# Output projection of a graph-attention kernel: two-pass fp32 products against three fp32r products of high and low parts

## The chip, the core and the metric

The kernel runs on one core of a Trainium2 chip. One core has TensorE (PE, matrix products; its weight loads are listed as PEld), VectorE (DVE), ScalarE (ACT), GpSimd (POOL) and SyncE (SP, which here only issues DMAs). The metric is the device time of one launch in microseconds; lower is better.

## What is computed

For each of 16 graphs x (512 nodes, 256 features), with one 0/1 matrix adj for all:

```python
q, k, v = x @ Wq.T + bq, x @ Wk.T + bk, x @ Wv.T + bv      # 8 heads of 32
scores = einsum('bhqd,bhkd->bhqk', q, k) / sqrt(32);  scores[adj == 0] = -inf
out = softmax(scores) @ v                                   # the heads, side by side: (512, 256)
x = layernorm(x + (out @ Wo.T + bo))                        # the output projection
h = x @ W                                                   # (512, 128)
e = leaky_relu(h @ a[0] + (h @ a[1]).T, 0.2) - 1e9 * (1 - adj)
x = layernorm(x + concat([softmax(e) @ h, h]))
```

## The kernel before, in words

One iteration handles one graph b and is cut into 16 steps u (`for u in range(U)`), one for each pair of a head and a half of the query rows (two tiles of 128 queries, s = 0 and 1). All steps of graphs 2 to 14 are one hardware loop; graphs 0, 1 and 15 and a closing part (`last_layer1`) are written out. In step u each engine has fixed work:

- PE turns the two normalised tiles of step u (L389, four 128x128 transposes each into `pt_bank`), and makes the two score tiles of step u+4 (L382, one product of 512 columns each, into `s_bank`). After every fourth step (u = 0, 4, 8, 12) comes `pv` (L405): 16 fp32 products of 32 columns of weights into `o_bank`, the heads' outputs of four heads for 256 queries.
- DVE masks the score tiles of step u+3 and takes their row minimum (L901), takes a reciprocal of two sums (L907), and in even steps copies the second turned tile (L913).
- ACT copies the first turned tile (L690), in odd steps the second too (L694), and takes the two exponentials of step u+3 (L683, with a sum). After a `pv` it copies `o_bank` to `ot` (L722, `ot_copy`).
- POOL multiplies the probabilities of step u+1 by the reciprocal (L1216).

`pt_bank` and `s_bank` are single, so PE can't turn step u+1 before the copies of step u, and can't make the next scores before DVE's mask has read the last. Engines meet through semaphores alone.

Everything else is side work, and belongs to the graph before (output projection of its second half, layer norms, the whole second layer) or after (projections to q, k, v). A table for each engine (`pe_place`, `act_place`, `dve_place`, `pool_place`) gives each piece a place (step, position in the step); `beside(u, n)` runs what stands at that place, and the numbers in the table are the whole schedule. Position 0 is ahead of the step's first work, 2 behind the transposes on PE, 3 behind a `pv` on PE (behind `ot_copy` on ACT), 4 late in the step.

Two kinds of products exist. q, k and v use `three_products` (L355 to L357) on fp32r tiles: high times high, high times low, low times high, where the high part is written as fp32r by ACT and the low part (value minus high part) by DVE. The output projection (L414, `out_projection(half, i)`) uses plain fp32 on `ot` and `wo`: for a tile of 128 nodes two products of 256 columns, and each stands in the trace as two MATMUL records. Four tiles a graph: two (`half` 0) late in the graph's own iteration, two (`half` 1) early in the next.

Of the kernel before, what the change touches and what calls it, by code (L numbers as in the profile page):

```python
# [19 lines left out]
F32 = mybir.dt.float32  # L20
# [13 lines left out]
def gat_kernel(nc, x, adj, Wq, bq, Wk, bk, Wv, bv, Wo, bo, W1, a1, out):  # L34
# [23 lines left out]
    with ExitStack() as ctx:  # L58
# [13 lines left out]
        wo = sb("wo", [P, C, D])  # L72
# [27 lines left out]
        ot = sb("ot", [P, C, N])  # L100
# [89 lines left out]
        ot_done = sem("ot_done")  # L190
# [155 lines left out]
        def _(pe):  # L346
# [46 lines left out]
            def pv(quad, b):  # L393
# [7 lines left out]
                wait(pe, ot_done, quads_before)  # L401
# [110 lines left out]
            }  # L512

            def last_layer1(c):

                pv(U // G - 1, c)
                wait(pe, ot_done, 4 * c + 4)
# [45 lines left out]
            def iteration(b, has_next, has_main, has_prev, has_late):  # L563
# [5 lines left out]
                def beside(*at):  # L569
                    if not has_prev and at == pe_place["mask_t0"]:  # L570
                        mask_transposed(0)
# [4 lines left out]
                    if has_prev and at == pe_place["wo_half1_tile0"]:  # L576
                        wait(pe, ot_done, 4 * c + 4)
                        wait(pe, y_done, 2 * c + 1)
                        out_projection(1, 0)
                    if has_prev and at == pe_place["wo_half1_tile1"]:  # L580
# [5 lines left out]
                    if has_late and at == pe_place["pv1_half1"]:  # L586
                        pv1(1, m2)
                    if has_prev and at == pe_place["x1_half1"]:
# [3 lines left out]
                    if has_prev and at == pe_place["h"]:  # L592
                        wait(pe, x1t_copied, 2 * c + 2)
                        wait(pe, y_done, 2 * c + 2)
                        layer1_h()
                    if has_next and at == pe_place["x_tile0"]:
# [9 lines left out]
                    if has_prev and at == pe_place["node0"]:  # L606
                        wait(pe, h_copied, 2 * c + 2)
                        node_broadcast(0, m2)
# [749 lines left out]
```

## Time and profile before

| | us |
|---|---|
| median of 3 runs | 854.77 (853.55 to 855.63) |
| the profiled execution | 851.87 |
| its span in the trace | 850.0 |
| busy PE / DVE / ACT / POOL | 824.5 / 711.2 / 719.2 / 635.3 |

Busy time is the union of an engine's instructions. PE's instructions overlap in the trace: each MATMUL is shown until its last column has passed the array, while the next has already started. What one costs in a row is therefore read from the distance of two starts, not from its length. The same holds in a smaller way for ACT (a copy of 0.58 us is followed by the next instruction after 0.46 us) and DVE.

### The profile page before, as it was taken

The numbers are of one execution on the slowest core, as the hardware profiler recorded it, in microseconds if no ns is written. First come the engines' busy times: TensorE is split into PE (matmuls) and PEld (weight loads), VectorE is DVE, ScalarE is ACT, GpSimd is POOL, SyncE is SP. The second block draws the span as 40 slices with busy tenths as digits, with TensorE's granted clock in tenths as the row PEclk, the third lists the DMA queues.
The fourth block names the chain that finished last, engine by engine and source line by source line (L and its number), as shares of the span: only waits on it lengthen the run. The fifth ranks groups of instructions, "written<-read, shape, count | busy, mean of one in ns | idle before, by whom it ended". The sixth has DMA issues, their size and how long they took to land. (4 is left out here: it accounts for less than half of the span.)

```text
span 850.0 us, 24983 instructions
## 1 busy us (share of the span) xinstructions
PE 824.5 (97%) x6856; PEld 674.2 (79%) x6856; DVE 711.2 (84%) x2306; ACT 719.2 (85%) x1717; POOL 635.3 (75%) x860
## 2 busy tenths in 40 slices
PE   7899999999999999999999999999999999999975
PEld 5677888887888888788887888878788888878755
DVE  5777888889888898888989888888988889888855
ACT  4998888898988888898988889889888988889934
POOL 3647496886969779596877969688696977869864
PEclk9999999999999999999999999999999999999998
DMA  7324241423414143241424324142341414333101
GB/s 227 96 57 95 64 104 48 129 81 96 111 49 113 51 120 90 83 102 59 114 62 111 99 73 101 53 119 74 99 111 50 114 46 127 83 89 97 39 2 50
DMA packets 60895, 74.13 MB, mean 87 GB/s; under 512 B 15936, under 2 KB 33984, under 8 KB 60864
## 3 DMA queue, kind: packets, MB, share of 16 engines
q1 hardware_dynamic: 55904, 68.73, 30.3%
q10 hardware_dynamic: 4704, 4.49, 2.0%
q0 software_dynamic: 256, 0.52, 0.2%
q8 instruction: 15, 0.25, 0.1%
q14 instruction: 16, 0.13, 0.1%
HBM read 14.94 MB, written 8.42 MB: 27 GB/s over the span
## 5 line engine op out<-in xcount | busy, mean ns | idle before, releaser
L1216 POOL TENSOR_SCALAR probs<-probs,rden 128x512 f32<-128x512 f32 x512 | 349.1, 698 | 159.8 <-DVE rden L907 159.6
L901 DVE CUSTOM_DVE_ANT_0 probs<-s_bank,mask 128x512 f32<-128x512 f32 x512 | 337.0, 685 | 78.7 <-PE s_bank L382 69.9
L683 ACT ACTIVATE probs<-probs,row_min 128x512 f32<-128x512 f32 x512 | 371.8, 727 | 9.5 <-DVE row_min L901 9.2
L389 PE MATMUL pt_bank<-ident,probs 128*128 128x128 f32 x2048 | 269.6, 273 | 1.6 <-POOL probs L1216 0.6
L389 PEld LDWEIGHTS pt_bank<-ident,probs 128*128 128x128 f32 x2048 | 236.7, 140 | 40.7 <-issue 9.7
L382 PE MATMUL s_bank<-k_stack,q_stack 96*128 96x512 f32 x512 | 195.4, 446 | 4.2 <-DVE row_min L901 2.8
L690 ACT COPY pt<-pt_bank 128x512 f32<-128x512 f32 x256 | 149.8, 585 | 29.8 <-PE pt_bank L389 29.1
L405 PE MATMUL o_bank<-pt,v_cur 128*32 128x256 f32 x2048 | 123.8, 382 | 0.7 <-ACT pt L690 0.7
L382 PEld LDWEIGHTS s_bank<-k_stack,q_stack 96*128 96x128 f32 x512 | 87.6, 189 | 34.4 <-issue 17.2
L683 ACT ACTIVATION_READ_ACCUMULATOR probs<-probs,row_min 128x1 f32 x512 | 100.1, 195 | 0.0
L405 PEld LDWEIGHTS o_bank<-pt,v_cur 128*32 128x32 f32 x2048 | 60.2, 109 | 44.3 <-issue 10.6
L1248 POOL TENSOR_TENSOR edge<-edge,shift_rows 128x512 f32<-128x512 f32 x60 | 93.3, 1572 | 0.0
L913 DVE COPY pt<-pt_bank 128x512 f32<-128x512 f32 x128 | 87.6, 684 | 2.1 <-PE pt_bank L389 2.1
L694 ACT COPY pt<-pt_bank 128x512 f32<-128x512 f32 x128 | 73.7, 576 | 0.0
L414 PE MATMUL m<-wo,ot 128*128 128x256 f32 x256 | 65.6, 380 | 1.2 <-ACT ot L722 1.2
L458 PE MATMUL m<-h,edge 128*128 128x129 f32 x480 | 59.1, 276 | 0.0
L722 ACT COPY ot<-o_bank 128x256 f32<-128x256 f32 x64 | 23.5, 368 | 41.4 <-PE o_bank L405 41.4
L458 PEld LDWEIGHTS m<-h,edge 128*128 128x128 f32 x480 | 55.9, 192 | 1.5 <-issue 0.2
L355 PE MATMUL m<-xt_hi,qkv_hi 128*128 128x512 f32 x128 | 54.9, 429 | 1.3 <-DVE xt_lo L881 0.5
L1221 POOL TENSOR_TENSOR rstd<-variance,neg_half 128x2 f32<-128x2 f32 (+1 forms) x66 | 46.0, 696 | 12.9 <-DVE neg_mean L929 6.0
L356 PE MATMUL m<-xt_lo,qkv_hi 128*128 128x512 f32 x128 | 50.6, 396 | 0.0
L357 PE MATMUL m<-xt_hi,qkv_lo 128*128 128x512 f32 x128 | 50.5, 395 | 0.0
(114 smaller groups left out, 1213.0 us busy)
## 6 DMA issues: line engine op xcount, KB each, us to landing
q_stack<-q_hi SPq DMA_DIRECT2D x252, 64.0 KB, 2.0
k_stack<-k_hi SPq DMA_DIRECT2D x248, 64.0 KB, 2.0
x_in<-in_x_dram SPq DMA_DIRECT2D x16, 512.0 KB, 3.6
q_stack<-q_lo SPq DMA_DIRECT2D x128, 64.0 KB, 2.0
k_stack<-k_lo SPq DMA_DIRECT2D x124, 64.0 KB, 2.0
out_dram<-z SPq DMA_DIRECT2D x15, 512.0 KB, 3.4
shift_rows<-shift_scratch ACTq DMA_DIRECT2D x15, 256.0 KB, 3.5
probs<-in_adj_dram SPq DMA_DIRECT2D x1, 1024.0 KB, 7.3
```

Of the source, the lines that this page charges most:

```text
L382: nc.tensor.matmul(s_bank[:, s, :], q_stack[:, head, q_tile], k_stack[:, head, :], start=True, stop=True).then_inc(scores_done, 1)
L389: mm = nc.tensor.transpose(pt_bank[:, s, kt, :], probs[:, u % RING, s, kt * P:(kt + 1) * P], ident[:, :])
L405: mm = nc.tensor.matmul(o_bank[j * DH:(j + 1) * DH, 0:HALF], v_cur[:, kt, head * DH:(head + 1) * DH], pt[:, G * (quad % 2) + j, kt, :], st ...
L414: mm = nc.tensor.matmul(m0[:, i * D:(i + 1) * D], ot[:, c, rows], wo[:, c, :], start=(c == 0), stop=(c == C - 1))
L458: mm = nc.tensor.matmul(bank[:, i * (O1 + 1):(i + 1) * (O1 + 1)], edge[:, kt, (2 * half + i) * P:(2 * half + i + 1) * P], h[:, kt, F:F + O ...
L683: nc.scalar.activation(p, p, ACT.Exp, bias=row_min[:, u % RING, s:s + 1], scale=-1.0, accum_out=den[:, u % RING, s:s + 1]).then_inc(exp_do ...
L690: nc.scalar.copy(pt[:, u % (2 * G), :, 0:P], pt_bank[:, 0, :, :]).then_inc(pt0_done, 1)
L694: nc.scalar.copy(pt[:, u % (2 * G), :, P:HALF], pt_bank[:, 1, :, :]).then_inc(pt1_done, 1)
L901: nc.vector.tensor_tensor_reduce(probs[:, u % RING, s, :], s_bank[:, s, :], mask0[:, 2 * place(u)[1] + s, :], 1.0, TOP, ALU.add, ALU.min, ...
L913: nc.vector.tensor_copy(pt[:, u % (2 * G), :, P:HALF], pt_bank[:, 1, :, :]).then_inc(pt1_done, 1)
L1216: nc.gpsimd.tensor_scalar(p, p, rden[:, u % RING, s:s + 1], 1.0, ALU.mult, ALU.mult).then_inc(normed, 1)
L1248: nc.gpsimd.tensor_tensor(e, e, shift_view, ALU.add).then_inc(shift_added, 1)
```

## The change

The output projection becomes `three_products` on fp32r tiles. ACT's copy of `o_bank` writes the high part (`ot_high`), and a new DVE instruction `ot_low` writes `o_bank` minus the high part; it stands at the end of DVE's steps 0, 4, 8 and 12 and waits for ACT's copy. `pv` and the output projection wait for `ot_lo_done` where they waited for `ot_done`. The weights get a low part too, once, ahead of the first iteration.

```diff
-        wo = sb("wo", [P, C, D])
+        wo_hi = sb("wo_hi", [P, C, D], F32R)
+        wo_lo = sb("wo_lo", [P, C, D], F32R)
-        ot = sb("ot", [P, C, N])
+        ot_hi = sb("ot_hi", [P, C, N], F32R)
+        ot_lo = sb("ot_lo", [P, C, N], F32R)
...
-                wait(pe, ot_done, quads_before)
+                wait(pe, ot_lo_done, quads_before)
...
-                    mm = nc.tensor.matmul(m0[:, i * D:(i + 1) * D], ot[:, c, rows], wo[:, c, :],
-                                          start=(c == 0), stop=(c == C - 1))
+                    mm = three_products(m0[:, i * D:(i + 1) * D], ot_hi[:, c, rows], ot_lo[:, c, rows],
+                                        wo_hi[:, c, :], wo_lo[:, c, :], c == 0, c == C - 1)
...
-            pe.wait_ge(w_hi_done, 4)
+            pe.wait_ge(w_lo_done, 4)
...
+            def ot_low(b, quad):
+                group, half = divmod(quad, C)
+                wait(dve, ot_hi_done, (U // G) * b + quad + 1)
+                cols = slice(half * HALF, (half + 1) * HALF)
+                nc.vector.tensor_tensor(ot_lo[:, group, cols], o_bank[:, 0:HALF], ot_hi[:, group, cols].bitcast(F32),
+                                        ALU.subtract).then_inc(ot_lo_done, 1)
...
+            dve.wait_ge(w_hi_done, 4)
+            nc.vector.tensor_tensor(wo_lo[:, :, :].rearrange("p c d -> p (c d)"), wo_turned,
+                                    wo_hi[:, :, :].bitcast(F32).rearrange("p c d -> p (c d)"), ALU.subtract
+                                    ).then_inc(w_lo_done, 1)
...
+                    if has_main and u % G == 0 and u > 0:
+                        ot_low(b, u // G - 1)
+                    if has_prev and u == 0:
+                        ot_low(c, U // G - 1)
```

The four tables get other numbers too. One line of PE's:

```diff
-                "mask_t0": (0, 2), "pv1_half0": (0, 4), "wo_half1_tile0": (1, 3), "wo_half1_tile1": (2, 3),
+                "pv1_half0": (1, 0), "wo_half1_tile0": (1, 3), "mask_t0": (1, 4), "wo_half1_tile1": (2, 0),
```

What the tables do is seen in the order of the instructions. The loop body's PE, steps 6 to 8, before. L350 turns the two tiles of the next graph's x, L436 spreads a column of h, L355 begins the next graph's q:

```order
L389 MATMUL pt_bank<-ident,probs 128x128 x8
L237 ISA
L237 REGISTER_ALU
L350 MATMUL m<-ident,x_in 128x128 x8
L237 ISA
L382 MATMUL s_bank<-k_stack,q_stack 128x512
L436 MATMUL m<-ident,h 128x128 x4
L237 REGISTER_ALU
L382 MATMUL s_bank<-k_stack,q_stack 128x512
L389 MATMUL pt_bank<-ident,probs 128x128 x8
L237 REGISTER_ALU
L355 MATMUL m<-xt_hi,qkv_hi 128x512
```

The same engine now, steps 7 and 8 (the lines are three further down: L353 turns x, L385 scores, L392 turns probabilities, L408 is `pv`, L358 begins q):

```order
L353 MATMUL m<-ident,x_in 128x128 x4
L240 REGISTER_ALU
L385 MATMUL s_bank<-k_stack,q_stack 128x512
L240 REGISTER_ALU
L385 MATMUL s_bank<-k_stack,q_stack 128x512
L353 MATMUL m<-ident,x_in 128x128 x4
L392 MATMUL pt_bank<-ident,probs 128x128 x8
L240 ISA
L408 MATMUL o_bank<-pt,v_cur 32x256 x16
L240 ISA
L358 MATMUL m<-xt_hi,qkv_hi 128x512
```

x is turned one step later, and one transpose pair of probabilities and a `pv` now stand between it and q. q and k moved from step 7 to step 8.

The loop body's PE around the first half's output projection, steps 13 and 14, before:

```order
L414 MATMUL m<-wo,ot 128x256 x2
L237 ISA
L382 MATMUL s_bank<-k_stack,q_stack 128x512
L237 REGISTER_ALU
L382 MATMUL s_bank<-k_stack,q_stack 128x512
L414 MATMUL m<-wo,ot 128x256 x2
L389 MATMUL pt_bank<-ident,probs 128x128 x8
```

And now, steps 14 and 15:

```order
L358 MATMUL m<-wo_hi,ot_hi 128x256
L359 MATMUL m<-wo_lo,ot_hi 128x256
L360 MATMUL m<-wo_hi,ot_lo 128x256
L358 MATMUL m<-wo_hi,ot_hi 128x256
L359 MATMUL m<-wo_lo,ot_hi 128x256
L360 MATMUL m<-wo_hi,ot_lo 128x256
L240 ISA
L385 MATMUL s_bank<-k_stack,q_stack 128x512
L240 REGISTER_ALU
L385 MATMUL s_bank<-k_stack,q_stack 128x512
L392 MATMUL pt_bank<-ident,probs 128x128 x8
```

Two products a tile became six, and both tiles stand one step later. The loop body's DVE at the end of step 12, before (L913 copies a turned tile, L907 is the reciprocal, L960 a piece of the second layer, L893 adds a bias to v, L901 the mask):

```order
L913 COPY pt<-pt_bank 128x4x128
L907 RECIPROCAL rden<-den 128x2
L960 SCALAR_TENSOR_TENSOR edge<-m,h,mask_t 128x512
L893 TENSOR_TENSOR v_new<-m,bias_v 128x512
L243 ISA
L901 ISA probs,row_min<-s_bank,mask 128x512
```

And now (L970 is the piece of the second layer, L916 the copy, L922 is `ot_low`, L889 the low part of k, L904 the mask):

```order
L970 SCALAR_TENSOR_TENSOR edge<-m,h,mask_t 128x512 x2
L916 COPY pt<-pt_bank 128x4x128
L240 REGISTER_ALU
L922 TENSOR_TENSOR ot_lo<-o_bank,ot_hi 128x256
L240 REGISTER_ALU
L889 SCALAR_TENSOR_TENSOR k_lo<-m,bias_k,k_hi 128x512
L910 RECIPROCAL rden<-den 128x2
L246 ISA
L904 ISA probs,row_min<-s_bank,mask 128x512
```

`ot_low` stands between the copy and the next step, and the next mask of scores is queued behind it.

## Rows read from the trace of the kernel before

**Rows 1.** The page: busy us (share of the span) and instructions of each engine.

```profile
PE 824.5 (97%) x6856; PEld 674.2 (79%) x6856; DVE 711.2 (84%) x2306; ACT 719.2 (85%) x1717; POOL 635.3 (75%) x860
```

**Rows 2.** Busy by stretch, two loop iterations: PE, PEld, DVE, ACT, POOL, clock, DMA share, GB/s.

```profile
411.50:461.90 50.40, 50.34 (x429) 41.44 (x425) 43.90 (x143) 44.27 (x106) 39.66 (x54) 1.00 0.33 89
461.90:512.20 50.30, 50.24 (x428) 41.39 (x424) 43.82 (x143) 44.26 (x106) 39.57 (x54) 1.00 0.33 89
```

**Rows 3.** Timeline of PE (start us, us, ...): h's products, graphs 8 and 9.

```profile
437.44 2.00 PE L430 MATMUL m<-w,x1t 128*128 128x134 f32 x16
...
487.78 1.43 PE L430 MATMUL m<-w,x1t 128*128 128x134 f32 x11
```

**Rows 4.** Timeline of PE: one tile of the output projection, and what follows.

```profile
414.32 1.03 PE L414 MATMUL m<-wo,ot 128*128 128x256 f32 x4
415.18 1.04 PE L389 MATMUL pt_bank<-ident,probs 128*128 128x128 f32 x8
```

**Rows 5.** Timeline of PE: half of v in three products of 256 columns, then scores.

```profile
457.26 0.28 PE L356 MATMUL m<-qkv_lo,xt_hi 128*128 128x256 f32 x1
...
458.58 0.63 PE L382 MATMUL s_bank<-k_stack,q_stack 96*128 96x512 f32 x2
459.05 1.04 PE L389 MATMUL pt_bank<-ident,probs 128*128 128x128 f32 x8
```

**Rows 6.** Timeline of PE: ahead of the half of v in step 15.

```profile
416.55 1.17 PE L389 MATMUL pt_bank<-ident,probs 128*128 128x128 f32 x8
...
417.69 0.28 PE L356 MATMUL m<-qkv_lo,xt_hi 128*128 128x256 f32 x1
```

**Rows 7.** Timeline of PE, then of DVE: ahead of the products of q.

```profile
442.49 1.04 PE L389 MATMUL pt_bank<-ident,probs 128*128 128x128 f32 x8
443.58 0.50 PE L355 MATMUL m<-xt_hi,qkv_hi 128*128 128x512 f32 x1
443.92 0.40 PE L356 MATMUL m<-xt_lo,qkv_hi 128*128 128x512 f32 x1
...
442.24 1.29 DVE L881 TENSOR_TENSOR xt_lo<-m,xt_hi 128x512 fp32r<-128x512 f32 x2 [0.46 <-ACT xt_hi L670]
```

**Rows 8.** Timeline, PE and DVE and ACT: a `pv` and what waits for it.

```profile
433.74 1.93 PE L405 MATMUL o_bank<-pt,v_cur 128*32 128x256 f32 x32
...
436.69 0.69 DVE L901 CUSTOM_DVE_ANT_0 probs<-s_bank,mask 128x512 f32<-128x512 f32 x1 [0.89 <-PE s_bank L382]
...
435.74 0.37 ACT L722 COPY ot<-o_bank 128x256 f32<-128x256 f32 x1 [0.91 <-PE o_bank L405]
```

**Rows 9.** Timeline of ACT: copies and an exponential back to back, and h's copy.

```profile
437.50 0.58 ACT L690 COPY pt<-pt_bank 128x512 f32<-128x512 f32 x1
437.96 0.73 ACT L683 ACTIVATE probs<-probs,row_min 128x512 f32<-128x512 f32 x1
...
438.68 0.58 ACT L694 COPY pt<-pt_bank 128x512 f32<-128x512 f32 x1
...
439.86 0.49 ACT L735 COPY h<-m 128x402 f32<-128x402 f32 x1
```

**Rows 10.** Timeline, all engines: ahead of the first iteration.

```profile
23.27 1.28 DVE L893 TENSOR_TENSOR v_new<-m,bias_v 128x512 f32<-128x512 f32 x2
...
23.75 1.04 PE L389 MATMUL pt_bank<-ident,probs 128*128 128x128 f32 x8
...
24.55 0.67 DVE L901 CUSTOM_DVE_ANT_0 probs<-s_bank,mask 128x512 f32<-128x512 f32 x1
```

**Rows 11.** Timeline of PE: the second of two turned masks in a row, graph 0.

```profile
42.83 0.66 PE L452 MATMUL m<-ident,edge 128*128 128x128 f32 x4 [0.68 <-ACT mask_t L704]
```

**Rows 12.** Timeline, all engines: the closing part's output projection.

```profile
817.68 0.35 ACT L722 COPY ot<-o_bank 128x256 f32<-128x256 f32 x1
...
818.09 1.99 PE L414 MATMUL m<-wo,ot 128*128 128x256 f32 x8 [1.20 <-ACT ot L722]
...
822.11 0.61 DVE L981 SCALAR_TENSOR_TENSOR z<-m,rden,x 128x128 f32<-128x128 f32 x2
```

More of the change, by code:

```diff
@@ L189, in gat_kernel @@
         pv_done = sem("pv_done")
-        ot_done = sem("ot_done")
+        ot_hi_done = sem("ot_hi_done")
+        ot_lo_done = sem("ot_lo_done")
         wo_done = sem("wo_done")
@@ L516, in last_layer1 @@
                 pv(U // G - 1, c)
-                wait(pe, ot_done, 4 * c + 4)
+                wait(pe, ot_lo_done, 4 * c + 4)
                 wait(pe, y_done, 2 * c + 1)
@@ L576, in beside @@
                     if has_prev and at == pe_place["wo_half1_tile0"]:
-                        wait(pe, ot_done, 4 * c + 4)
+                        wait(pe, ot_lo_done, 4 * c + 4)
                         wait(pe, y_done, 2 * c + 1)
                         out_projection(1, 0)
+                    if not has_prev and at == pe_place["mask_t0"]:
+                        mask_transposed(0)
                     if has_prev and at == pe_place["wo_half1_tile1"]:
@@ L587, in beside @@
                         pv1(1, m2)
+                    if not has_prev and at == pe_place["mask_t1"]:
+                        mask_transposed(1)
                     if has_prev and at == pe_place["x1_half1"]:
@@ L595, in beside @@
                         layer1_h()
+                    if not has_prev and at == pe_place["mask_t2"]:
+                        mask_transposed(2)
+                    if has_prev and at == pe_place["node0"]:
+                        wait(pe, h_copied, 2 * c + 2)
+                        node_broadcast(0, m2)
                     if has_next and at == pe_place["x_tile0"]:
@@ L617, in beside @@
                         qk_tile(1, 0, m1)
+                    if has_next and at == pe_place["q1"]:
+                        wait(pe, qk_lo_done, 4 * a + 1)
+                        qk_tile(0, 1, m0)
                     if has_prev and at == pe_place["node1"]:
@@ L620, in beside @@
                         node_broadcast(1, m2)
-                    if has_next and at == pe_place["q1"]:
-                        wait(pe, qk_lo_done, 4 * a + 1)
-                        qk_tile(0, 1, m0)
                     if has_next and at == pe_place["k1"]:
@@ L629, in beside @@
                         v_half(0, m0)
+                    if not has_prev and at == pe_place["mask_t3"]:
+                        mask_transposed(3)
                     if has_main and at == pe_place["wo_half0_tile0"]:
-                        wait(pe, ot_done, 4 * b + 3)
+                        wait(pe, ot_lo_done, 4 * b + 3)
                         if has_next:
@@ L639, in beside @@
                         v_half(1, m1)
-                    if not has_prev and at == pe_place["mask_t3"]:
-                        mask_transposed(3)
                 for u in range(U):
@@ L817, in beside @@
                         mask_copy(0)
+                    if not has_prev and at == act_place["mask_t1"]:
+                        mask_copy(1)
                     if has_prev and at == act_place["x1t0"]:
@@ L827, in beside @@
                         x_hi(a, 1, m1)
-                    if not has_prev and at == act_place["mask_t1"]:
-                        mask_copy(1)
+                    if not has_prev and at == act_place["mask_t2"]:
+                        mask_copy(2)
+                    if has_prev and at == act_place["row_out"]:
+                        shift_row_out(c)
                     if has_next and at == act_place["q0"]:
@@ L849, in beside @@
                         edge_power(c, 1)
+                    if not has_prev and at == act_place["mask_t3"]:
+                        mask_copy(3)
                     if has_prev and at == act_place["exp2"]:
@@ L1144, in beside @@
                         shift_low(c)
+                    if has_prev and at == dve_place["shift_row"]:
+                        shift_row(c)
                     if has_next and at == dve_place["q0"]:
@@ L1166, in beside @@
                         row_stats(b, 0)
-                    if has_prev and at == dve_place["bend3"]:
-                        bend(c, 3)
                     if has_next and at == dve_place["v1"]:
```

70 lines of the change are left out of this document (28 added, 42 removed), and 36 rows, old and new, of tables (act_place, dve_place, pe_place, pool_place).

## The prediction, made before the changed kernel was run

> **What bounds the kernel now.** I read the page's busy times first, then the busy time of two loop iterations, then the timeline of PE, and of DVE and ACT at the places where PE has a hole. PE is busy 97% of the span, the others 75 to 85% [rows 1]. Inside an iteration PE is busy 50.34 of 50.40 us at full clock (the column shows 1.00, that is 2.4 GHz), DVE and ACT about 44, POOL under 40 [rows 2]. One piece of work recurs after 487.78 - 437.44 = 50.34 us [rows 3]: that is the period, and graphs 1 to 14 cost it or a little less. But a MATMUL is shown until its last column has left the array, so short holes don't show as idle time. They show in the distance of starts. Eight transposes of 128 columns cost 8 x 0.109 = 0.87 us (the 1.04 us shown are 7 x 0.109 and the length of the last, 0.27). Ahead of q they start at 442.49 and so make room at 443.36; q's second product starts at 443.92, and at 0.23 us for a product of 512 columns its first could have begun at 443.69: PE waited 0.33 us there, for the low part of x (DVE wrote the two from 442.24 to 443.53 [rows 7]). In step 15 the transposes' 416.55 + 0.87 = 417.42 stands against 417.69 - 0.12 = 417.57: 0.15 us [rows 6]. So of 50.34 us at least 49 are work that PE must do; a lighter product on PE is worth nearly its full length, as long as the other engines' 6 us of room an iteration hold.
>
> **The product.** One tile of the projection now takes 415.18 - 414.32 = 0.86 us [rows 4]. Three products of high and low parts with 256 columns are in the trace for v: from the second of twelve to the scores 458.58 - 457.26 = 1.32 us for 11, 0.12 each [rows 5]. Six make 0.72. A tile saves 0.14, and there are 64. Two of them (first half of graph 15) stand in an iteration where nothing is left to make PE late, and I count them at nothing: 62 x 0.14 = 8.7 us. I take the rows of v because shape, types and alternation of weights are the same. Bounds: for a loss the six would have to cost over 0.143 each, and none of the eleven does; the saving is not above 0.22 a tile, with the price per pass of the fp32 product (0.86 / 8 = 0.108) for each of the six: 0.65 a tile, 13.3 us in all.
>
> The Trainium skill counts passes: in "FP8 and Floating Point Precision", section "TensorE Precision Notes", a true fp32 product goes through the array four times, as the products of high and low halves with each other. By that rule three passes in place of four would save a quarter, 13 us instead of 8.7; rows 5 show 0.12 instead of 0.108 for a pass of fp32r, and the sum keeps to the rows.
>
> **What it adds to DVE.** Four `ot_low` an iteration. The trace has no such subtraction of 256 columns. The same kind of instruction with 512 columns takes 1.28 / 2 = 0.64 [rows 10], one with 128 takes 0.61 / 2 = 0.31 [rows 12]; a third of the way up gives 0.4, and the two are the bounds. 4 x 0.4 = 1.6 us on an engine with 6.4 us of room: costs nothing by amount. By place: `ot_low` waits for ACT's copy, and DVE's next mask is queued behind it; behind that mask wait PE's next scores and ACT's exponential. Now: the `pv` started at 433.74 and ended at 435.67, ACT began its copy at 435.74, and DVE stood idle 0.89 us until 436.69, when the scores behind `pv` came [rows 8]. A consumer of ACT's copy starts 818.09 - 817.68 = 0.41 after the copy's start [rows 12]. So `ot_low` starts 0.07 + 0.41 = 0.5 after the `pv`, and ends at 0.9; the mask takes 0.61, with 0.1 for the signal: 1.6 us. PE does in that time two scores (0.47 [rows 5]), eight transposes (0.87) and, by the new table, at least one piece of side work ahead of the next scores (both a half of pv1 and a tile of the projection in step 1, h in 5, half of q in 9, half of v in 13; the shortest, q, is 6 x 0.23 = 1.4): 2.7 us or more. Cover 1.1 us; the cost is nothing, and if the cover were gone it would be the excess, four times an iteration. Much of `ot_low` fills idle time that DVE has there anyway. The new waits on `ot_lo_done` have no price in the loop: the next `pv` comes four steps later, the projection's first tile two steps after its third quarter, and in step 1 pv1 and the transposes (2.7 us) stand between.
>
> **What is moved.** (a) The hole ahead of q. Between the last turned x and q stand now scores, a node transpose and eight transposes (1.8 us); in the changed order it is eight transposes and a `pv` (0.87 + 2.0 = 2.9 us). The chain is ACT's copy of x (0.46 as the copies of rows 9), DVE's two subtractions (1.29 [rows 7]) and signals, some 2.1. The hole goes: -0.33 an iteration. (b) Steps 6 and 7 become short on PE, 1.34 + 0.44 = 1.8 us each (transposes and scores, one side transpose; before, 2.7 and 4.1). ACT needs 0.46 + 2 x 0.72 = 1.9 in step 6 and half a microsecond more in 7 [rows 9], and starts step 6 late, since it takes h (two copies, 0.49 and a shorter one, some 0.55 together) and an exponential (0.72) only after PE's products at the end of step 5, about 1.0 us into PE's step 6. Then a copy, two exponentials, a copy, one exponential and the second copy follow (3.6): 4.6 us, and a signal. PE asks for that copy, to turn the second tile of step 8, after 1.8 + 1.8 + 0.44 + 0.44 = 4.5. A new wait of 0.2 us, with bounds 0 and 0.6 (the latter if ACT is another exponential's half late). (c) The hole of step 15 stays. Together -0.13 an iteration, times 14: -1.8. All other moves on ACT, DVE, POOL keep their instructions and cost nothing where the room above covers them; POOL now has two of its long additions in a row ahead of its work for step 14, with 10 us of room in an iteration [rows 2].
>
> **The two ends.** Ahead of the first iteration DVE is the late one: two additions and the next mask are back to back at 23.27 and 24.55, and PE turns its first tile at 23.75 [rows 10]. The low part of wo (0.6 us, 512 columns) is put between them and PE now waits for it: +0.6. In graph 0 the masks turned two in a row cost 0.68 us of waiting [rows 11]; they are apart now: -0.7. At the close the projection waits for one more engine: 0.4 for `ot_low` and a signal, +0.5; the copy ahead of it stays behind ACT's last exponential of the edges, as before.
>
> **Sum.** -8.7 - 1.8 + 0.6 - 0.7 + 0.5 = -10.1 us against the profiled execution (851.87, span 850.0): 841.8. The median of the runs is 2.9 above that execution, so I put the time at 854.8 - 10.1 = 844.7, and round down to 844.3, as small unseen holes (x's transposes, pv1) are more likely to close than to grow while DVE and ACT have room. The period would fall to 49.65.
>
> **Rivals.**
> 1. More is saved: the wait of (b) doesn't come and the holes all close (0.48 x 14 = 6.7 in place of 1.8), or a pass costs 0.108 (13.3 in place of 8.7). -15 us either way: 839.8. For it: PE's holes are small and the tables differ at nearly every place. Against: steps 6 and 7 are shorter than ACT's. Chance 0.16.
> 2. Less is saved: ACT or DVE come late in the short steps 6, 7 and 10, PE waits 0.4 us more in every iteration than I count: -10.1 + 5.6 = -4.5, 850.3. For it: ACT has 44.3 us in a period of 49.7, and now unevenly against PE. Chance 0.10.
> 3. Slower: the cover behind `pv` is not there, because ACT reaches its copy late (side copies of x1 and the row's DMA stand ahead of it in steps 4 and 8), `ot_low` holds the mask, and PE's scores wait the length of `ot_low` four times an iteration: 4 x 0.4 - 0.56 - 0.13 = +0.9, times 15 = +13.6: 868. It decides when ACT's copy starts more than 1.1 us after the end of `pv`; in rows 8 it starts 0.07 after. Chance 0.08.
> 4. No change: waits of the size of the gain, 0.6 an iteration, as in 2 but worse: 854.8. Chance 0.04.
>
> **How the numbers follow.** Forecast 0.62 (its own range 841 to 848, from (b)'s bounds and the ends), the rivals 0.16, 0.10, 0.08, 0.04. The range 837 to 851 leaves out slower, no change and the far end of the first. Faster by over 0.2% (1.7 us, about what runs of this kernel can tell): 0.62 + 0.16 + 0.10 = 0.88; within 0.04; slower 0.08.
>
> **What would show it.** In the changed profile: h's products recur after 49.6 to 49.7 us; six MATMULs of 256 columns in 0.72; q's first product right behind `pv`; a hole of about 0.2 between the two turned tiles of step 8; `ot_low` 0.4 long, DVE busy 45.5 of a period; PE's scores of steps 1, 5, 9 and 13 not waiting for row_min. A period above 50, or idle time of PE put down to DVE's mask behind an `ot_low`, would make the prediction wrong; so would a distance of 0.14 between the six products.

## The result

The changed kernel takes 849.72 us (median of 6 runs, 848.83 to 851.36) against 853.45 us of the kernel before (852.97 to 855.63) in the same rounds: a ratio of 0.9952, interval [0.9937, 0.9967]. That is 3.7 us less, and the interval is clear of the 0.2% below which the prediction would have called it no change. Forecast were 10.1 us less than the 854.8 then known, rounded down to 844.3. The direction holds, the size does not: more than half of the expected gain is missing. The profiled executions differ by 2.35: 851.87 before, 849.52 after; spans 850.0 and 847.6. They are not an even pair: the mean granted clock was 0.997 in the profile before and 0.992 in the one after, while over all launches the medians are 0.996 (73 launches beside the experiments, 0.991 to 0.998) and 0.994. So the pair of profiles shows less of the gain than the launches do, and the clock, which in these two profiles was halved at the two ends alone, is likely part of that.

The page after, busy time and instructions of each engine, to be laid beside [rows 1]:

```profile
PE 819.3 (97%) x6984; PEld 677.7 (80%) x6984; DVE 740.3 (87%) x2371; ACT 716.8 (85%) x1717; POOL 636.2 (75%) x860
```

Busy time by stretch of the changed kernel: one loop iteration, which answers to [rows 2], and four stretches of the two ends that are needed further down (columns: PE, PEld, DVE, ACT, POOL, granted clock, DMA share, GB/s).

```profile
410.30:460.20 49.90, 49.84 (x440) 41.49 (x432) 45.54 (x147) 44.06 (x108) 39.71 (x54) 1.00 0.33 89
...
21.00:25.60 4.60, 2.34 (x8) 1.14 (x9) 4.48 (x14) 3.30 (x9) 1.55 (x3) 1.00 0.46 118
25.60:29.00 3.40, 3.40 (x17) 3.10 (x16) 2.88 (x11) 2.41 (x6) 3.40 (x5) 0.50 0.41 100
...
818.00:824.30 6.30, 3.87 (x31) 3.24 (x29) 5.40 (x23) 0.97 (x2) 2.37 (x5) 1.00 0.00 0
824.30:831.10 6.80, 5.52 (x23) 4.72 (x24) 0.48 (x4) 2.07 (x4) 4.00 (x7) 0.50 0.21 72
```

DVE went from 43.9 to 45.5 of an iteration, as worked out ahead. PE is still shown busy nearly all the time, so the saving has to be read from the distance of starts. The timeline of PE after: h's products of graphs 8 and 9 (their line is now L433).

```profile
437.25 2.00 PE L433 MATMUL m<-w,x1t 128*128 128x134 f32 x16
...
487.12 2.00 PE L433 MATMUL m<-w,x1t 128*128 128x134 f32 x16
```

487.12 - 437.25 = 49.87 us, where [rows 3] give 50.34 and the forecast was 49.65. For the whole program I take the distance from the first scores of one graph to those of the next, in the same way. The first number is the iteration of graph 0, the last one the tail, from graph 15's first scores to the end of the span:

```
                      g0     g1     g2     g3     g4 to g14    tail
before               43.56  48.24  50.39  50.36  50.35        86.08
after                44.42  47.94  49.72  51.50  49.87        87.99
difference           +0.86  -0.30  -0.67  +1.14  -0.48 x 11   +1.91
forecast             -0.4   -0.7   -0.7   -0.7   -0.69 x 11   -0.1
```

The forecast's -10.1 is spread here as its sum has it: two tiles of 0.14 in graph 0 beside the +0.6 and -0.7, two of graph 14 and two of graph 15 in the tail beside the +0.5. The differences add up to -2.3, which is the difference of the spans. Against the forecast the loop misses 0.21 in each of eleven iterations (2.3 us), graph 1 0.4, graph 3 1.8, the start 1.2 and the tail 2.0: together the 7.7 us that are missing in the profiled execution. So there are four questions: what the loop gives back, what happened once in graph 3, and what happened at each end.

### The profile page after: what moved, and what is told of

It reads as the page before. It is cut to its first block and busy times, and to the rows that moved or that the text cites. A ratio compares the mean times of both kernels' runs of the same rounds, so it can differ in the third digit from the quotient of the medians.

```text
span 847.6 us, 25356 instructions
## 1 busy us (share of the span) xinstructions
PE 819.3 (97%) x6984; PEld 677.7 (80%) x6984; DVE 740.3 (87%) x2371; ACT 716.8 (85%) x1717; POOL 636.2 (75%) x860
## 5 line engine op out<-in xcount | busy, mean ns | idle before, releaser
L904 DVE CUSTOM_DVE_ANT_0 probs<-s_bank,mask 128x512 f32<-128x512 f32 x512 | 335.5, 684 | 40.1 <-PE s_bank L385 33.8
L392 PE MATMUL pt_bank<-ident,probs 128*128 128x128 f32 x2048 | 271.8, 274 | 6.0 <-ACT pt L693 2.2
L392 PEld LDWEIGHTS pt_bank<-ident,probs 128*128 128x128 f32 x2048 | 236.0, 141 | 37.6 <-issue 12.8
L385 PE MATMUL s_bank<-k_stack,q_stack 96*128 96x512 f32 x512 | 196.4, 443 | 4.8 <-DVE row_min L904 2.4
L408 PE MATMUL o_bank<-pt,v_cur 128*32 128x256 f32 x2048 | 123.8, 382 | 0.1
L385 PEld LDWEIGHTS s_bank<-k_stack,q_stack 96*128 96x128 f32 x512 | 90.5, 189 | 39.0 <-issue 17.9
L408 PEld LDWEIGHTS o_bank<-pt,v_cur 128*32 128x32 f32 x2048 | 60.2, 109 | 43.6 <-issue 10.8
L916 DVE COPY pt<-pt_bank 128x512 f32<-128x512 f32 x128 | 87.6, 684 | 3.0 <-PE pt_bank L392 2.6
L358 PE MATMUL m<-xt_hi,qkv_hi 128*128 128x512 f32 x128 | 54.9, 429 | 0.5 <-DVE xt_lo L884 0.5
L1250 POOL TENSOR_SCALAR x<-y,neg_mean,rstd 128x256 f32<-128x256 f32 x64 | 35.0, 553 | 14.8 <-DVE z L991 11.2
L910 DVE RECIPROCAL rden<-den 128x2 f32<-128x2 f32 x256 | 40.2, 157 | 4.8 <-issue 4.2
```

Of the source, the lines that this page charges most:

```text
L358: nc.tensor.matmul(dst, hi_w, hi_x, start=first, stop=False)
L385: nc.tensor.matmul(s_bank[:, s, :], q_stack[:, head, q_tile], k_stack[:, head, :], start=True, stop=True).then_inc(scores_done, 1)
L392: mm = nc.tensor.transpose(pt_bank[:, s, kt, :], probs[:, u % RING, s, kt * P:(kt + 1) * P], ident[:, :])
L408: mm = nc.tensor.matmul(o_bank[j * DH:(j + 1) * DH, 0:HALF], v_cur[:, kt, head * DH:(head + 1) * DH], pt[:, G * (quad % 2) + j, kt, :], st ...
L904: nc.vector.tensor_tensor_reduce(probs[:, u % RING, s, :], s_bank[:, s, :], mask0[:, 2 * place(u)[1] + s, :], 1.0, TOP, ALU.add, ALU.min, ...
L916: nc.vector.tensor_copy(pt[:, u % (2 * G), :, P:HALF], pt_bank[:, 1, :, :]).then_inc(pt1_done, 1)
```

## The experiments

Two theories stood at first. One: the product saves what was worked out, and the new places give part of it back through new short waits. The other: `ot_low` in DVE's queue costs it, by its length or by its wait for ACT's copy. To tell them apart, the two halves of the change were run alone. What each experiment gives in the table's terms (start, steady loop, tail) is the quantity to compare, as single launches of the kernel before ranged from 850.4 to 856.3 us.

**Experiment 1: the new product on the old places.** Everything of the diff except the four tables.

```diff
-                wait(pe, ot_done, quads_before)
+                wait(pe, ot_lo_done, quads_before)
...
+                    if has_main and u % G == 0 and u > 0:
+                        ot_low(b, u // G - 1)
```

> The three products with ot_low, in the places of the kernel before. Theory 1 (the product gives its 0.14 us a tile everywhere, and the new places give and take nothing together): the period falls from 50.35 by 4 x 0.144 = 0.58 to 49.78, the first iteration grows by about 0.9 as in the changed kernel, and the time is 853.5 - 14.5 x 0.57 + 0.9 + 0.5 = 846.6, some 3 us below the changed kernel. Rival (the old places can't hide ot_low, the new ones were needed for it): a period above 50.0 with PE waiting for row_min in the steps behind each pv, 850 or more.

Measured: 888.36 us, ratio 1.0419 [1.0397, 1.0442]. Slower by 35 us; the period is 52.34, +2.00. Here is what the forecast's third rival described. One iteration's waits of this kernel (waiting instruction, releaser: us in total, times, longest):

```profile
DVE ot_lo L922 <- ACT ot_hi L725: 3.8, 3, 1.6
```

and its timeline, DVE and PE and ACT:

```profile
426.69 0.37 ACT L725 CAST ot_hi<-o_bank 128x256 fp32r<-128x256 f32 x1 [0.90 <-PE o_bank L408]
...
427.10 0.42 DVE L922 TENSOR_TENSOR ot_lo<-o_bank,ot_hi 128x256 fp32r<-128x256 f32 x1 [1.34 <-ACT ot_hi L725]
...
428.16 0.68 DVE L896 TENSOR_TENSOR v_new<-m,bias_v 128x512 f32<-128x512 f32 x1
...
428.89 0.39 PE L358 MATMUL m<-wo_hi,ot_hi 128*128 128x256 f32 x1 [0.73 <-DVE v_new L896]
...
440.83 0.35 ACT L725 CAST ot_hi<-o_bank 128x256 fp32r<-128x256 f32 x1
...
441.21 0.42 DVE L922 TENSOR_TENSOR ot_lo<-o_bank,ot_hi 128x256 fp32r<-128x256 f32 x1 [1.65 <-ACT ot_hi L725]
```

DVE stands idle 1.34 us until the `pv` is through and ACT has copied `o_bank`; only then comes `v_new`, queued behind `ot_low`, and PE asks for `v_new` to have its bank for the first tile of the projection: 0.73 us of idle PE. At 441.21 ACT itself is late, since its copy comes behind a turned tile and an exponential; DVE waits 1.65. The instruction takes 0.42 us; the wait ahead of it is three or four times that. PE itself hardly waits for `ot_lo` in this kernel (`PE m L358`: 2.7 us, once in the whole program): the loss comes by what is queued behind it.

**Experiment 2: the new places alone.** The four tables of the changed kernel on the old product.

```diff
-                "mask_t0": (0, 2), "pv1_half0": (0, 4), "wo_half1_tile0": (1, 3), "wo_half1_tile1": (2, 3),
+                "pv1_half0": (1, 0), "wo_half1_tile0": (1, 3), "mask_t0": (1, 4), "wo_half1_tile1": (2, 0),
```

> The new places with the plain fp32 projection, no ot_low. Theory 1: the hole of 0.33 us ahead of q is gone, but holes of about 0.25 (second turned tile of step 8) and four of 0.1 came in its place, so the period is 50.35 + 0.08 = 50.43, and the first iteration is near the one before, 43.6. Time 853 to 856. Rival (the new places are good and it is ot_low and the wait for it that ate the gain): a period of 50.0 or less, 849 or less.

Measured: 855.56 us, 1.0020 [1.0006, 1.0034]. The period is 50.31, that is -0.03; the tail is 87.55, +1.5. The moves were forecast to bring 0.13. So the places gain nothing by themselves, in the loop they lose nothing either, and a good part of the longer tail is theirs. Between this kernel and the changed one lie 50.31 - 49.87 = 0.44 us an iteration, of the 0.58 by which four tiles are shorter.

**Experiments 5 to 7: length or wait, in the old places.** In experiment 5 the low part of the heads is left out, and its product uses the high part again. Experiment 6 is the same with a DVE instruction of 256 columns that waits for nobody in `ot_low`'s place. In experiment 7 `ot_low` stands behind the first mask of the next step.

```diff
-                    mm = three_products(m0[...], ot_hi[:, c, rows], ot_lo[:, c, rows],
+                    mm = three_products(m0[...], ot_hi[:, c, rows], ot_hi[:, c, rows],
```

```diff
             def ot_low(b, quad):
-                wait(dve, ot_hi_done, (U // G) * b + quad + 1)
-                nc.vector.tensor_tensor(ot_lo[...], o_bank[...], ot_hi[...], ALU.subtract)
+                nc.vector.bn_stats(junk[:, quad, :], bias_v[:, :])
```

```diff
                         mask(g + LEAD, (u + LEAD) % U, 0)
+                    if has_main and u % G == 1 and u > 1:
+                        ot_low(b, u // G - 1)
```

> Old places, six fp32r products a tile, but ot_low is left out: the product that used the heads' low part uses the high part again, and PE waits for ACT's copy alone. Theory 2 (the whole loss in the old places is DVE's new instruction and its wait): period 50.35 - 0.58 = 49.8, time about 846 (the low part of wo at the start stays). Rival (the products themselves cost more there than 0.72 a tile): 50.3 or more.

> As the kernel before it, with an instruction of DVE at ot_low's place that takes about as long (statistics of 256 columns, 0.33 us back to back) and waits for nothing. It computes nothing that is used. Theory 2 (it is the wait for ACT's copy, behind which the next reciprocal, masks and additions are queued, not the length): period within 0.3 of the kernel without it, 49.8 to 50.1. Rival (DVE has no room for 1.4 us an iteration at these places): period above 50.8, half or more of the way to 52.34.

> Old places, full three products, ot_low moved from the end of steps 0, 4, 8, 12 to behind the first mask of steps 1, 5, 9, 13. Theory 2: by then ACT's copy is done and DVE doesn't wait, so most of the loss goes: period 50.6 or less, time 860 or less. Rival (length): period stays near 52.

Measured: 853.14 us, 0.9999 [0.9987, 1.0011], period 50.14; 853.47, 1.0003 [0.9991, 1.0014], period 50.19; 859.33, 1.0073 [1.0058, 1.0087], period 50.46. The length of an instruction in `ot_low`'s place costs 0.05 us an iteration, `ot_low` with its wait 52.34 - 50.14 = 2.20, and one mask later only 0.32. What is left there is again one wait. The summary of the tile `ot_lo` over the whole program (who waited: us, times) in experiment 7:

```profile
who waited for it (us, times):
  PE m L358: 5.6, 17
```

5.6 / 17 = 0.33 us, once an iteration. The same summary in experiment 1 tells of DVE's own idle time ahead of `ot_low`:

```profile
its engine sat idle before it (us, times) until:
  ACT ot_hi L725: 66.7, 49
```

and in the changed kernel:

```profile
its engine sat idle before it (us, times) until:
  ACT ot_hi L725: 9.5, 19
```

Experiment 5 shows a second thing, and it misses both values that were expected of it (49.8 and 50.3): with the low part gone altogether, the shorter products bring 50.34 - 50.14 = 0.20 of 0.58 us in the old places. The rest goes into waits that were shorter before. In step 15 it is 0.31 us instead of 0.15, read as in [rows 6], behind the next `pv` the first scores take 0.47 us to the next start instead of 0.34, and the 0.3 ahead of q stays. That DVE and ACT, which get through their share of a step no faster than before, are what PE now meets is the likely reason; no experiment made them faster.

**Experiments 9 and 12: the same in the new places.** The edits of experiments 5 and 7 on the changed kernel, one launch each; experiment 9 leaves out the low part of the heads, as experiment 5 did.

> New places, ot_low left out, its product uses the high part again; read for the period alone. Theory 2b (in the new places ot_low costs only the 0.1 us by which the masks behind step 0 come late): 49.87 falls to 49.74, which is the 50.31 of the new places with fp32 products less 0.58. Rival (the products themselves open holes): the period stays at 49.85 or more.

> The changed kernel with ot_low behind the first mask of steps 1, 5, 9 and 13; read for the period. Theory 2 (only the wait for ACT's copy costs, and in the new places it is already covered at three of four): 49.87 changes by less than 0.15 either way. Rival (a new place must always be paid, since the projection's tile of step 1 now comes close): 50.1 or more.

Measured: 853.33 us with a period of 49.85, and 856.75 us with 50.13. Without `ot_low` the loop is as long as with it (49.87): in the new places it costs nothing, not even the 0.1 that was expected. One mask later it costs 0.27, as the rival of that expectation had it. Single times of these two say little, their starts differ by several us; the periods, alike within 0.1 us in each trace but for one iteration of 50.17 in experiment 9, are what the experiments were for.

**Experiments 3 and 4: the wait at the start.** The timeline of PE in the changed kernel, at the place of [rows 10]:

```profile
25.21 1.64 PE L392 MATMUL pt_bank<-ident,probs 128*128 128x128 f32 x8 [1.29 <-DVE wo_lo L1044]
```

PE waits 1.29 us for the low part of wo, and from 0.4 us after this tile's start it runs 3.4 us at half its clock: the stretch 25.60 to 29.00 above has 0.50 (1.2 GHz) in the clock's column. The kernel before has 1.00 (2.4 GHz) there, and its only such stretch ahead of the last microseconds is in the closing part. Its busy time by stretch:

```profile
21.00:25.00 4.00, 3.02 (x16) 2.06 (x16) 3.88 (x13) 3.89 (x10) 1.53 (x3) 1.00 0.47 122
25.00:29.00 4.00, 3.28 (x18) 1.91 (x16) 3.91 (x14) 3.74 (x10) 4.00 (x6) 1.00 0.43 104
...
830.80:834.20 3.40, 3.35 (x17) 2.96 (x17) 1.04 (x2) 2.27 (x5) 1.34 (x3) 0.50 0.27 89
```

Both kernels turn wo into a bank that isn't wanted at once, and make its low part later, in iteration 0; experiment 3 on the changed kernel, 4 on that of experiment 1.

```diff
-            pe.wait_ge(w_lo_done, 4)
...
+                    if not has_prev and at == (2, 4):
+                        wo_low()
```

> The changed kernel, with wo turned in bank m1 and its low part taken by DVE at the end of step 2 of graph 0, so that PE doesn't wait ahead of its first turned tile. Theory 1 (the 1.3 us wait there is followed by a stretch of 3.4 us at a granted clock of 0.5, and both cost): no such stretch in the first iteration, which shrinks from 44.42 to 43.5 or less, and the time falls by about 1 us to 848.7. Rival (DVE is the late engine in the first iteration, and the 0.6 us of the instruction cost the same wherever it stands): first iteration 44.2 or more, time unchanged.

> The kernel of the first experiment with wo's low part at the end of step 2 as in the third. Theory 1: both gains add, period 49.78 and first iteration 43.5, 845.6 us. Rival as in the two: 849 or more.

Measured: 850.91 us, 0.9971 [0.9958, 0.9985], and 885.91, 1.0379 [1.0356, 1.0401]. In experiment 3 PE turns its first tile at 23.79 with no wait, graph 0 takes 43.43 instead of 44.42, and graphs 1 to 3 give it back (48.33, 50.44, 51.9 instead of 47.94, 49.72, 51.5). In time no difference to the changed kernel can be measured, where 1 us less was expected. In experiment 4 graph 0 takes 43.76 instead of 45.77, and it is 2.4 us faster than experiment 1. The half clock came at 24.3 in experiment 3 although the wait was gone, and not at all at the start of experiment 4, so the wait alone does not decide it. Busy time by stretch in experiment 3:

```profile
24.30:27.70 3.40, 3.32 (x13) 2.41 (x12) 3.40 (x13) 2.23 (x7) 2.83 (x4) 0.50 0.43 106
```

**Experiment 10: nothing but the clock.** Transposes of the identity into the free `o_bank`, 3 to 14 at a place, where PE would stand idle at the start and in the closing part. They compute nothing that is used.

```diff
+            for i in range(6):
+                nc.tensor.transpose(o_bank[:, 0:P], ident[:, :], ident[:, :])
             pe.wait_ge(w_lo_done, 4)
...
                 for half, bank in ((0, m1), (1, m2)):
+                    for i in range((3, 14)[half]):
+                        nc.tensor.transpose(o_bank[:, 0:P], ident[:, :], ident[:, :])
```

> The changed kernel with idle stretches of TensorE at both ends filled by transposes of the identity into the free bank o_bank (24 and 9 at the start, 27 in the closing part). Theory 4 (the granted clock of 0.5 after PE's idle stretches costs 1 us at the start and 1.3 at the close): no half-clock stretch before 35 us and at most one of 3.4 us in the closing part, first iteration below 44, the part behind graph 15's start below 87, time 1 to 2 us below the changed kernel's 849.7. Rival (the clock is a bystander, other engines are what the ends wait for): time within 0.5 us of it, or longer by the added instructions.

Measured: 849.15 us, 0.9955 [0.9938, 0.9972]. The busy time by stretch of the two ends:

```profile
21.00:33.00 12.00, 11.29 (x81) 9.27 (x80) 10.50 (x33) 10.18 (x27) 7.53 (x11) 1.00 0.48 120
812.00:844.00 32.00, 25.45 (x223) 22.32 (x221) 19.25 (x71) 12.55 (x26) 15.27 (x22) 1.00 0.07 25
```

Both ends stay at 1.00. Graph 0 takes 43.60 instead of 44.42, the tail 85.57 instead of 87.99: 3.2 us by the parts of one profile. The time of the launches does not show them: 849.15 against 849.72 us can't be told apart, where 1 to 2 us less were expected. In the profile graph 3 took 52.21, and the first scores came 1.8 us later than in that of the changed kernel (19.3 against 17.5; they come anywhere from 17.5 to 20.7 in the profiles); whether the other launches lost their gain in the same way is open. What holds in every launch is the clock: a mean of 0.998 or 0.999 in all 20 launches of the three kernels with such fillers (10, 11, 14), 0.989 to 0.995 in the six of the changed kernel.

**Experiment 8: SyncE's queue.** In graph 3 of the changed kernel PE waits for DMAs. Its timeline, PE and then SyncE, whose rows are the issues of the copies that stack q and k for the scores:

```profile
165.39 0.73 PE L385 MATMUL s_bank<-k_stack,q_stack 96*128 96x512 f32 x2 [0.69 <-DMA k_stack<-k_hi]
...
169.54 0.72 PE L385 MATMUL s_bank<-k_stack,q_stack 96*128 96x512 f32 x2 [0.41 <-DMA k_stack<-k_hi]
...
153.43 1.35 SPq L282 DMA_DIRECT2D k_stack<-k_lo  x1
...
158.69 1.32 SPq L282 DMA_DIRECT2D k_stack<-k_hi  x1
...
454.30 0.59 SPq L282 DMA_DIRECT2D k_stack<-k_lo  x1
```

An issue takes 0.59 us, but five to nine of those in the first 170 us of a profile take 0.9 to 2.0. Six issues make one head's rows, one head after the other, and the whole row begins when q and k of the next graph are done. q and k stand a step later in the changed kernel: from the last issue of a head, and 2.0 us to its landing by the page, the kernel before has some 2.3 and 1.4 us to spare ahead of the scores of heads 2 and 3, the changed one 0.75 and 0.36. With that little to spare two long issues reach PE. It is the places that do it: experiment 2, with the old product, has 51.40 in graph 3 too. Experiment 8 lets the rows of q go before k is there.

```diff
-                wait(sp, qk_hi_done, 4 * a + 2 * group + 2)
+                wait(sp, qk_hi_done, 4 * a + 2 * group + 1)
                 stack_rows(sp, head, *Q_ROWS, (0, 1, 2), stacked)
+                wait(sp, qk_hi_done, 4 * a + 2 * group + 2)
                 stack_rows(sp, head, *K_ROWS, (0, 1, 2), stacked)
```

> The changed kernel; SyncE issues the DMAs of a head's three q rows when q's parts are done, and only k's rows wait for k's parts (it waited for both). Theory 3 (the new places left 0.36 and 0.75 us between the landing of the rows of heads 3 and 2 and their first use, where there were 1.4 and 2.3, and the slow DMA issues of the first 160 us, 1.0 to 1.9 us in place of 0.6, now reach PE): graph 3's iteration falls from 51.5 to 50.2 or less, the loop's others stay at 49.87, and the time falls by 1 to 2 us. Rival (the 51.5 has another cause, or the timed runs lack it): the iteration stays above 51 and the time is within 0.5 us.

Measured: 849.22 us, 0.9947 [0.9935, 0.9960]; graph 3 takes 50.12 instead of 51.50, the loop 49.87, the tail 87.96. There are now 2.1 and 1.7 us to spare, and the stall is gone although an issue of 1.74 us stands at 160 us in this profile. Among all profiles graph 3 takes 0.6 to 2.4 us more than the loop's other iterations in each of the seven with the new places and without this edit, and 0.3 at most in the three with it. The two times differ by 0.5 us, which the intervals don't tell apart.

**Experiment 11: 8 and 10 together.** The diffs of both on the changed kernel.

> The changed kernel with the q rows issued early (experiment 8) and the filled stretches (experiment 10). If both theories hold the gains add: graph 3's iteration 50.1, no half-clock stretch at the start, 846.5 to 847.5 us. If the fillers cost what they give: 849.

Measured: 846.43 us, 0.9919 [0.9899, 0.9939]: 43.59, 47.69, 49.70, 49.92, then 49.86, tail 85.58. The expectation was 846.5 to 847.5 if both gains add. By its ratio it is 6.9 us faster than the kernel before, and its median is 3.3 below the changed one's (their intervals just meet at 0.9937 to 0.9939). It is the best version that was run.

**Experiments 13 and 14: one of the small waits of the loop.** DVE's row statistics of the first half (L945 and what follows) stand at the end of step 15 in the new places, ahead of the masks for which PE's scores behind `pv` wait. They are moved to steps 0 and 1 of the next iteration; experiment 13 on the changed kernel, 14 on that of experiment 11.

```diff
-                    if has_main and at == dve_place["moments0"]:
-                        row_stats(b, 0)
+                    if has_prev and at == (0, 4):
+                        row_stats(c, 0)
```

> The changed kernel, with the statistics of the first half moved on DVE from the end of step 15 to the end of step 0 (and their sums to step 1) of the next graph. Theory 5 (of the 0.58 us that the shorter products free, 0.12 an iteration is lost because DVE's pile at the end of step 15 makes the masks of step 0 late for PE's scores): the wait of 0.09 us ahead of the scores behind step 0's pv goes, and with it the period falls from 49.87 to 49.78 or less. Rival (the loop branch and ACT's copies make these holes): period unchanged within 0.03, or longer since x1's normalisation comes late.

> Experiment 11's kernel with the same move. Theory 5: 846.4 less 14 x 0.1 = 845.0. Rival: 846.4 or more.

Measured: 856.37 us, 1.0027 [1.0011, 1.0044], period 50.08; and 848.74, 0.9946 [0.9927, 0.9965], period 50.00. The wait behind the `pv` of step 0 went, as its cause demanded, but one of 0.29 us opened at the transposes of step 3. Likely it is the layer norm, which now starts later and reaches POOL and ACT later; that was not tried by itself. The move loses 0.13 to 0.2 an iteration, where a gain of 0.1 was expected.

## What of the prediction held, and what failed

**What held.** A tile of the projection measures 0.72 us, in the timeline of PE after, which answers to [rows 4]:

```profile
425.64 0.36 PE L358 MATMUL m<-wo_hi,ot_hi 128*128 128x256 f32 x1
425.84 0.28 PE L359 MATMUL m<-wo_lo,ot_hi 128*128 128x256 f32 x1
...
426.31 0.28 PE L360 MATMUL m<-wo_hi,ot_lo 128*128 128x256 f32 x1
426.43 0.64 PE L385 MATMUL s_bank<-k_stack,q_stack 96*128 96x512 f32 x2
```

The second tile in a row shows it without the change of shape: 426.91 to 427.62 is 0.71. A pass takes 0.12. By the rule of passes in the Trainium skill ("FP8 and Floating Point Precision", section "TensorE Precision Notes") a tile would have come to 0.65; it measured 0.72, and the rows of v were the better guide. `ot_low` takes 0.42 us where 0.4 was put, and in the loop the cover worked out for it is real, as the timelines of ACT and DVE show at the place of [rows 8]:

```profile
435.50 0.37 ACT L725 CAST ot_hi<-o_bank 128x256 fp32r<-128x256 f32 x1 [0.49 <-PE o_bank L408]
...
435.91 0.42 DVE L922 TENSOR_TENSOR ot_lo<-o_bank,ot_hi 128x256 fp32r<-128x256 f32 x1 [0.35 <-ACT ot_hi L725]
...
436.32 0.67 DVE L904 CUSTOM_DVE_ANT_0 probs<-s_bank,mask 128x512 f32<-128x512 f32 x1
```

0.41 us from the start of the copy to `ot_low`, 0.41 to the mask, and PE has other work. Experiment 9 confirms it. Experiment 1 shows that this was no small matter: with the same instruction in the old places the third rival's mechanism appears, and costs +2.0 us an iteration where 0.9 was put. The forecast argued from the new order, and in this its argument held.

The hole ahead of q is gone and the wait of part (b) has come. The same timeline of PE, places of [rows 7]:

```profile
443.71 1.29 PE L392 MATMUL pt_bank<-ident,probs 128*128 128x128 f32 x8
444.92 1.93 PE L408 MATMUL o_bank<-pt,v_cur 128*32 128x256 f32 x32
446.79 0.50 PE L358 MATMUL m<-xt_hi,qkv_hi 128*128 128x512 f32 x1
...
454.14 0.81 PE L385 MATMUL s_bank<-k_stack,q_stack 96*128 96x512 f32 x2
454.86 1.07 PE L392 MATMUL pt_bank<-ident,probs 128*128 128x128 f32 x8
```

q begins 1.87 us after `pv`, which is what a `pv` takes ahead of scores too (433.50 to 435.37). Turning a step's tiles ahead of a `pv` takes 0.97 elsewhere (457.63 to 458.60) and 1.21 here: 0.24, forecast 0.2.

**The step that failed in the loop** is the sentence that all other moves cost nothing where the room of an engine covers them, and with it the term 62 x 0.14, which takes the full length of the saving as given. Room is a sum over an iteration, and a wait comes from one step. The periods say how much each half lost. The moves alone were to bring 0.13 and brought 0.03 (50.31 in experiment 2). The product on top of them was to bring 0.56 and brought 0.44 (49.87). Together 0.22 us an iteration are missing. Some of the waits can be pointed at: two scores behind turned tiles take 454.86 - 454.14 = 0.72 in step 10 instead of 0.56, and do so in experiment 2 as well (457.79 to 458.50), so this one belongs to the places. Only with the shorter product come two more of some 0.08 us, ahead of the `pv` of step 0 and behind it. The old places show the same from the other side: there the shorter product lost two thirds of its gain (experiment 5). A shorter PE turns places that were just covered into waits. The forecast rounded down because small holes were more likely to close than to grow; they grew.

**Graph 3** is a queue that the forecast did not look at. It named SyncE nowhere, though part (a) moves q and k past a step, and SyncE's DMAs start with them. That is +1.8 us against the forecast in this profile, gone in experiment 8. How large it is in a launch hangs on where the long issues fall.

**The start** was put at -0.4 in graph 0 (the wait for wo's low part +0.6, the mask's wait -0.7, two shorter tiles -0.3) and is +0.86. The wait for the mask [rows 11] is gone. The wait for the low part was put at 0.6 and is shown as 1.29: by [rows 10] the additions end at 24.5 and the low part at 25.1, where PE had turned its tile at 23.75. It costs graph 0 about 1.0, since experiment 3, which has the same 3.4 us of half clock and not the wait, takes 43.43 instead of 44.42. The forecast did not think of the half clock at all. What it costs can be read from the kernels that have the new product, the new places and this wait, and differ in how long the clock was halved in graph 0:

| half clock in graph 0 | kernel | graph 0's iteration |
|---|---|---|
| none | experiments 10, 11, 14 (with fillers) | 43.60, 43.59, 43.59 |
| 3.4 us | changed, experiment 8 | 44.42, 44.52 |
| 6.8 to 6.9 us | experiments 9, 12, 13 | 45.12, 45.11, 45.02 |

So 3.4 us at half clock cost 0.8 here, and 43.56 - 0.7 - 0.3 + 1.0 + 0.8 = 44.4 is the iteration measured; experiment 2, with neither the wait nor the half clock, and the old product, has 42.63. The stretch is there in the profiles of all nine kernels that have the wait and no fillers, and in one (experiment 3) of the four that have no wait (the kernel before and experiments 2, 3 and 4). The Trainium skill says in "TensorE: Matmul & The Clock Gate", section "Part 1: The HAM clock gate", that it varies from run to run how much of one kernel's start runs at the lower clock; the mean clocks of 0.991 to 0.998 over the launches of the kernel before show that the amount varies, but not where in the launch it lies. What decides it in a launch stays open.

**The tail** was put at -0.1 and is +1.9. It has three parts. In graph 15 there is no next graph's work, and the new places leave steps bare: from its first scores to its last `pv` it takes 52.2 us instead of 51.0 (52.85 in experiment 2, so this is the places' doing). The largest piece is in the timeline of PE after:

```profile
808.36 1.11 PE L392 MATMUL pt_bank<-ident,probs 128*128 128x128 f32 x8 [1.36 <-ACT pt L693]
```

The forecast counted the first half's two tiles at nothing, and the moves in it too; they cost 1.1. From the last `pv` to the projection it is 0.2 us less than before. The forecast's +0.5 for `ot_low` is there: PE starts the projection 0.97 idle, waiting for `ot_lo`,

```profile
814.75 0.39 PE L358 MATMUL m<-wo_hi,ot_hi 128*128 128x256 f32 x1 [0.97 <-DVE ot_lo L922]
```

that is 0.92 after the copy's start at 813.83, where [rows 12] have 0.41. But the copy itself did not stay where it was, as the forecast had it: it comes 2.0 us after the start of the `pv` instead of 2.7. From the projection on, the closing part takes 32.9 us instead of 31.9, although the two short tiles save the 0.3 that was put for them. In it the half clock holds for 6.8 us instead of 3.4, after a stretch in which PE was busy 3.87 of 6.30 us. With fillers and no half clock there it takes 30.4, and in the profile of experiment 12, which has no fillers and happened to keep 1.00 from 816 to 850 us, 30.9. So this part of the loss is the clock's, and it differs from launch to launch.

**Which rival was it?** The second (less is saved, 850.3) comes near in time, but by luck: only a part of its mechanism is there. The waits in short steps were 0.2 us an iteration, not 0.4, and more than half of the shortfall lies at the ends and in graph 3, which no rival named.

## What to carry to other kernels

An instruction that waits for another engine costs its wait, not its length, and the wait is paid by what is queued behind it: here 2.2 us against 0.05 an iteration, for some 0.4 us of DVE each. Work taken from the engine that is busy 97% comes through only where this engine is the late one step by step; add up the waits that a shorter step uncovers in its neighbours, and expect them to grow. Look at the DMA queue whenever its producers move, and at the first and last iterations apart, where side work is missing and PE's granted clock fell to half after stretches with idle time. Fillers into a free bank held it up in every launch; they gave back 3.2 us by the parts of one profile, nothing that could be measured in time alone, and 2.8 us of median on top of experiment 8. When a profile is compared with a profile, compare the granted clocks of the two launches first.

## What the runs showed of the hardware

SyncE's issue of a 64 KB copy takes 0.59 us in the loop, but in every profile five to nine of those in the first 170 us take 0.9 to 2.0, and in most profiles one or two more do in graph 15; why was not found. Around each `pv` (products with 32 columns of weights between products with 128) PE loses some 0.3 us, before and after alike: eight transposes ahead of it take 0.97 (457.63 to 458.60) instead of 0.87, its eight groups of products stand 0.216 apart but take 1.87 to the next work instead of 1.73, and the first product behind it takes 0.33 to the next start instead of 0.23. That the change of shape is the reason was not tested. Transposes of no use, in stretches where PE would be idle, kept the granted clock at 1.00 to the last 3 us of the span in the profiles of all three kernels that have them.
